# A routed feed-forward kernel with 67 token slots in place of 68

## The chip, the cores and the metric

The kernel runs on one core of one Trainium2 chip. The metric is the device time of one execution in microseconds (us); the kernel before took 1117.71 us, the median of 3 runs between 1116.94 and 1118.95.

## The reference

The input is 8192 tokens (32 sequences of 256) of 128 numbers. Three layers follow one another, each added to its input:

```python
x = x + 0.5 * ffn(layernorm(x))
x = x + attention(layernorm(x))     # 16 heads of 8, a block mask
x = x + 0.5 * ffn(layernorm(x))     # the same weights as the first
```

The feed-forward layer is routed. A token goes to the one of 4 groups with the highest macro score, and there through both of the group's 2 experts, each of 256 hidden units: `silu(x @ gate) * (x @ up)`, weighted by the token's scores, and then `@ down`. So each token needs one group's 512 gate columns, 512 up columns and 512 down rows.

## The kernel before, in words

Each feed-forward layer is a pass of two parts, `sort(r)` and `ffn(r)`, with r = 0 before attention and r = 1 after it. The passes are written five times over, once for each engine, and the engines meet only at semaphores; within an engine the order is the order of the source.

**The slots.** The tokens are put in order of their group, and each group begins at a multiple of 128, so that a slot of 128 places holds tokens of one group. A slot is a gather of 128 rows, a product with one group's weights and a scatter of 128 rows. `SLOTS = NT + GROUPS` (L32) is 64 + 4 = 68. Places that hold no token carry a row number beyond the table, and the gather and the scatter skip them.

**The sort.** VectorE finds the groups and each token's place (L997 to L1052). Then 16 steps turn token-to-place into place-to-token. In each, VectorE writes two one-hot tiles (L1061: `slot_hot` of SLOTS x 4 bf16 numbers and `place_hot` of 128 x 4), ScalarE and GpSimd multiply `slot_hot` by the token's partition and tile number (L743, L583), and TensorE adds the four products into one bank (L1342). The tiles have four buffers each. All of them lie in one stretch of SBUF (L271 to L277), one behind another, so that the buffers of `slot_hot` and `slot_num` are SLOTS x 4 x 2 bytes apart. Then VectorE works out each slot's group (L1071 to L1075) and its row numbers `ids` (L1080 to L1083).

**The slot loop.** `slot_loop` (L357) goes through the slots with an index u from 0 to RING - 1 = 11. The first round has only HEAD = SLOTS % RING slots, which take the last HEAD indices of the ring (u = 4 to 11 before); then come whole rounds. A slot's index chooses its place in the ring of gathered rows, and its parity w = u % 2 chooses the half of each double buffer (`sn`, `snT_hi`, `snT_lo`, `silu`, `hid`, `hidT`, and the banks of gate, up and the hidden transposes).

In each body TensorE makes the gate product of slot s (three matmuls of 512 columns, L1367 to L1369), transposes the hidden tile of slot s - 1 (four, L1378), makes the up product of slot s (three more, through the same lines), transposes the input of slot s + 2 (L1362), and makes the down product of slot s - 1 (L1413). At u = 0 the order differs: the hidden transposes stand ahead of the gate product, and the weight offsets are loaded anew. ScalarE copies the transposes and does the silu (L759, L763). VectorE normalises slot s + 3 (L1094), splits slot s + 1 into a high and a low half (L1101, L1106), multiplies (L1146) and adds the result to the input row (L1153); in pass 0 it takes the new row's statistics too (L1112, L1117).

GpSimd issues the gathers and scatters. It first gathers the slots of the short round (L615), and then in each body waits for a slot's result, scatters it (L606), and gathers the slot that is AHEAD = 8 further on (L609, L599). When SP has seen every scatter of pass 0 (L436 to L438), it loads the rows for attention (L473).

Of the kernel before, what the change touches and what calls it, by code (L numbers as in the profile page):

```python
# [21 lines left out]
P = 128  # L22
BATCH, SEQ, C = 32, 256, 128
TOK = BATCH * SEQ
NT = TOK // P
HEADS, HD = 16, 8
BLK = 64
GROUPS, EXPERTS = 4, 2
EF = EXPERTS * 256
FCH = EF // P  # L30
NLOG = GROUPS + GROUPS * EXPERTS
SLOTS = NT + GROUPS  # L32
RING = 12
AHEAD = 8
HEAD = SLOTS % RING
ROW = C + 4
MEAN, RSTD, W0 = C, C + 1, C + 2
XROW = C + 2
# [21 lines left out]
def macaron(nc, x, wq, bq, wk, bk, wv, bv, wo, bo, attn_scale, macro_w, micro_w, gate_w, up_w, down_w, out,  # L60
            row_dram, x1_dram, part_dram):
    with ExitStack() as ctx:
        def sb(name, shape, dt=F32):
            return ctx.enter_context(nc.sbuf_tensor(name, shape, dt))
# [13 lines left out]
        group_no = sb("group_no", [P, NT, GROUPS])  # L78
        slot_row = sb("slot_row", [P, SLOTS])
        wq_s = sb("wq_s", [P, C])  # L80
# [16 lines left out]

        rows = sb("rows", [P, NT, ROW])
        logits = sb("logits", [P, NT, NLOG])
# [4 lines left out]
        pos_in = sb("pos_in", [P, NT], BF16)  # L104
        ids = sb("ids", [P, SLOTS], I32)
        r_max = sb("r_max", [P, NT])
# [10 lines left out]
        pos_i = sb("pos_i", [P, P, INV], I32)  # L117
        slot_f = sb("slot_f", [P, SLOTS])
        slot_group = sb("slot_group", [P, SLOTS], I32)

# [144 lines left out]
        up_raw = ffn_space[:, 0:GROUPS * EF]  # L265
        slot_rows = prob1[:, :, :].rearrange("p h q -> p (h q)")[:, 0:RING * ROW].rearrange("p (u c) -> p u c", c=ROW)
        sort_space = prob0[:, :, :].rearrange("p h q -> p (h q)")
# [3 lines left out]
        hot_space = k_stack[1][:, :, :, :].rearrange("p u h t -> p (u h t)")  # L271
        hot_at = [0, HOTS * INV * P, HOTS * INV * (P + SLOTS), HOTS * INV * (P + 3 * SLOTS)]
        place_hot = hot_space[:, hot_at[0]:hot_at[1]].rearrange("p (w c u) -> p w c u", w=HOTS, u=INV)
# [83 lines left out]
        def slot_loop(eng, body):  # L357


            last = (SLOTS - HEAD) // RING  # L360
            for u in range(RING - HEAD, RING):
                body(0, u)
# [7 lines left out]
        def slot_stages(i, u):  # L370
            s = HEAD + RING * (i - 1) + u
            return s, dict(
# [8 lines left out]
        def loads(r, i, u):  # L381

            whole = (SLOTS - HEAD) // RING
            if u >= RING - HEAD:
                return r * (whole + 1) + i
# [16 lines left out]
        def _(sp):  # L402
# [33 lines left out]
            def all_scattered(r):  # L436
                for u in range(RING):
                    sp.wait_ge(f_scat[u], 16 * loads(r, (SLOTS - HEAD) // RING + 1, u))  # L438

# [67 lines left out]
        def _(pool):  # L507
# [83 lines left out]
            def ffn(r):  # L591
                last = (SLOTS - HEAD) // RING

                def fetch(i, u):

                    s, _ = slot_stages(i, u)
                    if s < SLOTS:
                        wait(pool, f_scat[u], 16 * loads(r, i, u))
                        g.indirect_dma_start(slot_rows[:, u, :], None, row_dram[r][:, :],  # L599
                                             bass.IndirectOffsetOnAxis(ap=ids[:, s:s + 1], axis=0),  # L600
                                             bounds_check=TOK - 1, oob_is_err=False).then_inc(f_load[u], 16)

                def body(i, u):
                    s, _ = slot_stages(i, u)
                    pool.wait_ge(f_out, r * SLOTS + s + 1)
                    g.indirect_dma_start(FFN_DST[r][:, :], bass.IndirectOffsetOnAxis(ap=ids[:, s:s + 1], axis=0),  # L606
                                         slot_out[:, u, 0:FFN_COLS[r]], None, bounds_check=TOK - 1,
                                         oob_is_err=False).then_inc(f_scat[u], 16)
                    fetch(i + (u + AHEAD) // RING, (u + AHEAD) % RING)  # L609

                pool.wait_ge(weights_lo, 1)
                step(g.memset(slot_rows[:, :, :], 0.0))
                pool.wait_ge(inv_ids, r + 1)
                pool.wait_ge(rows_out, 16 * 8 * (r + 1))
                for u in range(RING - HEAD, RING):  # L615
                    fetch(0, u)
                for u in range(RING - HEAD, RING):
                    body(0, u)
                for i in range(1, last + 1):
                    for u in range(RING):  # L620
                        body(i, u)
# [305 lines left out]
        def _(dve):  # L927
# [157 lines left out]
            def ffn(r):  # L1085
                first_n = r * SLOTS

                def norm(s, u, i):

                    n = first_n + s  # L1090
                    dve.wait_ge(f_load[u], 16 * (loads(r, i, u) + 1))
                    wait(dve, f_snT, n - 1)
                    row = slot_rows[:, u, :]
                    v_.tensor_scalar(sn[:, u % 2, :], row[:, 0:C], row[:, MEAN:MEAN + 1], row[:, RSTD:RSTD + 1],  # L1094
                                     ALU.subtract, ALU.mult).then_inc(f_sn, 1)

                def high_half(s, w):
                    n = first_n + s
                    dve.wait_ge(f_snT, n + 1)
                    wait(dve, f_up, n - 1)  # L1100
                    v_.tensor_copy(snT_hi[:, w, :], SNT[:, 0:P]).then_inc(f_hi, 1)  # L1101

                def low_half(s, w):
                    n = first_n + s
                    dve.wait_ge(f_hi, n + 1)
                    v_.tensor_tensor(snT_lo[:, w, :], SNT[:, 0:P], snT_hi[:, w, :].bitcast(F32),  # L1106
                                     ALU.subtract).then_inc(f_lo, 1)

                def statistics(s, u):

                    wait_apart(dve, f_sum, first_n + s + 1)
                    v_.bn_stats(stats[:, u, :], slot_out[:, u, 0:C]).then_inc(f_stats, 1)  # L1112

                def complete(s, u):

                    wait_apart(dve, f_stats, first_n + s + 1)
                    v_.bn_aggr(slot_out[:, u, MEAN:RSTD + 1], stats[:, u, :]).then_inc(f_out, 1)  # L1117

                norm(0, RING - HEAD, 0)
                norm(1, RING - HEAD + 1, 0)  # L1120
                high_half(0, 0)
                low_half(0, 0)
                norm(2, RING - HEAD + 2, 0)

                def body(i, u):
                    s, has = slot_stages(i, u)
                    n = first_n + s
                    w = u % 2
                    two_before = has["prev2"] and r == 0
                    if has["nxt"]:  # L1130
                        high_half(s + 1, 1 - w)
                    if two_before:
                        statistics(s - 2, (u - 2) % RING)
                    if has["nxt"]:
                        low_half(s + 1, 1 - w)
                    if has["nxt3"]:
                        norm(s + 3, (u + 3) % RING, i + (u + 3) // RING)
                    if two_before:
                        complete(s - 2, (u - 2) % RING)
                    if has["cur"]:  # L1140
                        dve.wait_ge(f_silu, n + 1)
                        dve.wait_ge(f_up, n + 1)
                        wait(dve, f_hT, n - 1)
                        for e in range(EXPERTS):
                            h = slice(e * 256, (e + 1) * 256)
                            ins = v_.scalar_tensor_tensor(hid[:, w, h], silu[:, w, h], slot_rows[:, u, W0 + e:W0 + e + 1],  # L1146
                                                          UP[w][:, h], ALU.mult, ALU.mult)
                        ins.then_inc(f_h, 1)
                    if has["prev"]:
                        p = (u - 1) % RING  # L1150
                        dve.wait_ge(f_y, n)

                        v_.tensor_tensor(slot_out[:, p, 0:C], slot_rows[:, p, 0:C], Y[:, 0:C],  # L1153
                                         ALU.add).then_inc(f_sum if r == 0 else f_out, 1)

                slot_loop(dve, body)
                if r == 0:
                    statistics(SLOTS - 1, RING - 1)
                    complete(SLOTS - 1, RING - 1)
# [141 lines left out]
        def _(pe):  # L1301
# [53 lines left out]
            def ffn(r):  # L1355
                first_n = r * SLOTS

                def transpose_in(s, w):
                    n = first_n + s
                    pe.wait_ge(f_sn, n + 1)  # L1360
                    wait(pe, f_lo, n)
                    t_.transpose(SNT[:, 0:P], sn[:, w, :], ident[:, :]).then_inc(f_snT, 1)  # L1362
# [55 lines left out]

                pe.wait_ge(rt_pos, r + 1)
                pe.wait_ge(weights_lo, 2)  # L1420
                transpose_in(0, 0)
                transpose_in(1, 1)
                slot_loop(pe, body)

            def bank_a(use):
# [243 lines left out]
```

## Time and profile before

| | us |
|---|---|
| median of 3 runs | 1117.71 |
| lowest, highest | 1116.94, 1118.95 |
| the profiled execution's own time | 1117.81 |
| its span | 1116.0 |
| TensorE matmul busy in it | 925.1 |
| VectorE busy | 789.0 |
| GpSimd busy | 602.0 |
| ScalarE busy | 551.2 |

The span goes from the first to the last instruction of the program; the execution's own time is 1.81 us longer. Busy times are of one profiled execution. An engine that is busy for most of the span is not for that the bound of every stage: the kernel has a router, two sorts, two slot loops and an attention stage one after another, and each has its own.

### The profile page before, as it was taken

The numbers are of one execution on the slowest core, as the hardware profiler recorded it, in microseconds if no ns is written. First come the engines' busy times: TensorE is split into PE (matmuls) and PEld (weight loads), VectorE is DVE, ScalarE is ACT, GpSimd is POOL, SyncE is SP. The second block draws the span as 40 slices with busy tenths as digits, with TensorE's granted clock in tenths as the row PEclk, the third lists the DMA queues.
The fourth block names the chain that finished last, engine by engine and source line by source line (L and its number), as shares of the span: only waits on it lengthen the run. The fifth ranks groups of instructions, "written<-read, shape, count | busy, mean of one in ns | idle before, by whom it ended". The sixth has DMA issues, their size and how long they took to land.

```text
span 1116.0 us, 25900 instructions
## 1 busy us (share of the span) xinstructions
PE 925.1 (83%) x7836; PEld 693.4 (62%) x7836; DVE 789.0 (71%) x3880; ACT 551.2 (49%) x1348; POOL 602.0 (54%) x746
## 2 busy tenths in 40 slices
PE   7736999999936888988888888888884399999996
PEld 7724888888713555665565655556552278888884
DVE  5595666666656788888888888888875855556553
ACT  5432334333312577776676767676672333333332
POOL 4045666666431566665655555665331566666662
PEclk9999999999955999999999999999996589999998
DMA  9074111111085334434443333344300611111110
GB/s 276 1 156 107 43 43 47 46 42 45 23 206 134 98 92 111 117 103 114 111 106 106 98 102 98 93 112 109 94 3 0 158 42 43 42 43 46 44 40 15
DMA packets 77995, 92.40 MB, mean 83 GB/s; under 512 B 9412, under 2 KB 68492, under 8 KB 72616
## 3 DMA queue, kind: packets, MB, share of 16 engines
q1 hardware_dynamic: 69160, 73.62, 25.4%
q0 software_dynamic: 8704, 17.13, 5.6%
q8 instruction: 70, 1.15, 0.4%
q14 instruction: 61, 0.50, 0.1%
HBM read 58.88 MB, written 30.22 MB: 80 GB/s over the span
## 4 chain that ended last, share of the span: by engine, by line
PE 54%; DVE 23%; ACT 9%; DMA 6%; issue 5%; POOL 1%; SPq 1%; POOLq 0%; ACTq 0%; DVEq 0%
PE bank L1413 11%; DVE bank L1180 10%; PE bank L1367 6%; PE bank L1369 6%; PE bank L1368 5%; PE bank L1378 5%; ACT prob L854 4%; DMA q_stack<-negmaxT 4%; PE bank L1437 3%; DVE k_stack L1061 3%; PE bank L1499 2%; DVE maxs L1180 2%; PE bank L1318 2%; PE bank L1483 2%; PE bank L1442 2%
## 5 line engine op out<-in xcount | busy, mean ns | idle before, releaser
L1180 DVE CUSTOM_DVE_ANT_0 bank<-bank,mask_qk 128x256 f32<-128x256 f32 (+1 forms) x1024 | 331.4, 392 | 83.9 <-PE bank L1462 78.9
L655 POOL TENSOR_SCALAR_AFFINE_SELECT prob<-prob 128x512 f32<-128x512 f32 x256 | 158.6, 635 | 205.4 <-ACT prob L854 205.0
L854 ACT ACTIVATE prob<-bank 128x512 f32<-128x512 f32 x384 | 219.4, 606 | 44.7 <-PE bank L1478 28.9
L1146 DVE SCALAR_TENSOR_TENSOR ffn_space<-ffn_space,prob,bank 128x256 f32<-128x256 f32 x272 | 118.6, 478 | 146.0 <-ACT ffn_space L763 142.9
L759 ACT COPY ffn_space<-bank 128x256 f32<-128x256 f32 x272 | 88.0, 376 | 251.1 <-PE bank L1378 251.1
L599 POOL DMA_INDIRECT prob<-token_rows,ids x136 | 140.0, 1030 | 48.0 <-issue 44.3
L1413 PE MATMUL bank<-down_s,ffn_space 128*128 x1088 | 153.7, 285 | 1.3 <-ACT ffn_space L759 1.3
L1413 PEld LDWEIGHTS bank<-down_s,ffn_space 128*128 128x128 f32 x1088 | 131.9, 191 | 24.2 <-issue 22.0
L1180 DVE DVE_READ_ACCUMULATOR2_ANT maxs<- 128x1 f32 x1024 | 146.0, 143 | 0.0
L1478 PE MATMUL bank<-q_stack,k_stack 98*128 98x256 bf16 x512 | 100.1, 278 | 13.3 <-DMA q_stack<-negmaxT 12.5
L1462 PE MATMUL bank<-k_stack,q_stack 96*128 96x256 bf16 x512 | 98.0, 285 | 11.7 <-DMA k_stack<-qk_parts 9.3
L606 POOL DMA_INDIRECT x<-norm_space,ids x68 | 68.9, 1014 | 59.5 <-DVE norm_space L1117 32.1
L606 POOL DMA_INDIRECT out<-norm_space,ids x68 | 68.9, 1013 | 57.7 <-issue 31.9
L763 ACT ACTIVATE ffn_space<-bank 128x512 f32<-128x512 f32 x136 | 83.7, 615 | 28.5 <-PE bank L1369 28.5
L1378 PE MATMUL bank<-ident,ffn_space 128*128 128x128 f32 x544 | 82.6, 275 | 4.4 <-DVE ffn_space L1146 4.4
L1499 PE MATMUL bank<-prob,v_aug 128*32 128x256 f32 x1024 | 82.1, 393 | 3.8 <-POOL prob L655 0.8
L1378 PEld LDWEIGHTS bank<-ident,ffn_space 128*128 128x128 f32 x544 | 67.2, 141 | 24.0 <-DVE ffn_space L1146 7.3
L1478 PEld LDWEIGHTS bank<-q_stack,k_stack 98*128 98x128 bf16 x512 | 45.7, 104 | 45.7 <-issue 20.3
L1483 PE MATMUL bank<-q_stack,k_stack 98*128 98x128 bf16 x512 | 51.7, 225 | 26.7 <-ACT prob L854 24.2
L1367 PE MATMUL bank<-gate_hi,snT_hi 128*128 x136 | 66.5, 489 | 3.9 <-DVE snT_lo L1106 2.2
L1462 PEld LDWEIGHTS bank<-k_stack,q_stack 96*128 96x128 bf16 x512 | 45.6, 100 | 32.1 <-DVE maxs L1180 11.9
L1367 PE MATMUL bank<-up_hi,snT_hi 128*128 x136 | 64.8, 476 | 0.0
(179 smaller groups left out, 1850.2 us busy)
## 6 DMA issues: line engine op xcount, KB each, us to landing
q_stack<-qk_parts SPq DMA_DIRECT2D x32, 576.0 KB
k_stack<-qk_parts SPq DMA_DIRECT2D x96, 192.0 KB
qk_parts<-ffn_space SPq DMA_DIRECT2D x64, 192.0 KB, 2.3
token_rows<-rows SPq DMA_DIRECT2D x16, 528.0 KB, 8.8
rows<-x SPq DMA_DIRECT2D x8, 520.0 KB, 7.2
rows<-in_x SPq DMA_DIRECT2D x8, 512.0 KB, 7.1
prob<-token_rows,ids POOLq DMA_INDIRECT x136, 2.6
x<-norm_space,ids POOLq DMA_INDIRECT x68, 2.3
```

The lines of the kernel that those rows point to most:

```text
L599: g.indirect_dma_start(slot_rows[:, u, :], None, row_dram[r][:, :], bass.IndirectOffsetOnAxis(ap=ids[:, s:s + 1], axis=0), bounds_check=TO ...
L606: g.indirect_dma_start(FFN_DST[r][:, :], bass.IndirectOffsetOnAxis(ap=ids[:, s:s + 1], axis=0), slot_out[:, u, 0:FFN_COLS[r]], None, bound ...
L655: g.affine_select(out=some, in_=some, compare_op=ALU.is_ge, fill=0.0, base=0, pattern=[[0, 4], [1, P]], channel_multiplier=-1).then_inc(pr ...
L854: s_.activation(dst, src[:, :], ACT.Exp).then_inc(st_free, 1)
L1146: ins = v_.scalar_tensor_tensor(hid[:, w, h], silu[:, w, h], slot_rows[:, u, W0 + e:W0 + e + 1], UP[w][:, h], ALU.mult, ALU.mult)
L1180: ins = v_.tensor_tensor_reduce(src[:, j * keys:(j + 1) * keys], src[:, j * keys:(j + 1) * keys], mask_qk[:, 0:keys], 1.0, LEAST, ALU.add, ...
L1367: t_.matmul(dst[:, :], snT_hi[:, w, :], hi[:, col], start=True, stop=False)
L1378: ins = t_.transpose(HT[1 - w][:, c * P:(c + 1) * P], hid[:, 1 - w, c * P:(c + 1) * P], ident[:, :])
L1413: ins = t_.matmul(Y[:, 0:C], hidT[:, 1 - w, c * P:(c + 1) * P], down_s[:, bass.ds(before + c * P, P)], start=(c == 0), stop=(c == FCH - 1))
L1462: ins = t_.matmul(dst[:, j * SEQ:(j + 1) * SEQ], q_stack[r][0:KMAX, u, h, 0:P], k_stack[r][0:KMAX, u, h, :], start=True, stop=True)
L1478: ins = t_.matmul(dst[:, j * SEQ:(j + 1) * SEQ], k_stack[r][0:KROWS, u, h, P:SEQ], q_stack[r][0:KROWS, u, h, :], start=True, stop=True)
L1499: t_.matmul(dst[:, 0:SEQ], v_aug[:, 2 * u + 1, h, :], prob1[:, h % 8, :], start=(k == 0), stop=False, skip_group_check=True)
```

## The change

`SLOTS` becomes (8192 + 4 x 127) // 128 = 67, the most slots that 8192 tokens in four groups can fill. HEAD becomes 7, so that the short round takes u = 5 to 11, and the first slot falls on an odd index. `FIRST_W` is that index's parity, 1 here; VectorE's first high and low half and TensorE's first two input transposes take their buffer halves from it. GpSimd's start gathers the 7 slots of the short round and, in the new lines, AHEAD - HEAD = 1 more. Before, HEAD and AHEAD were both 8.

```diff
-SLOTS = NT + GROUPS
+SLOTS = (TOK + GROUPS * (P - 1)) // P
 HEAD = SLOTS % RING
+FIRST_W = (RING - HEAD) % 2
...
                 for u in range(RING - HEAD, RING):
                     fetch(0, u)
+                for u in range(AHEAD - HEAD):
+                    fetch(1, u)
                 for u in range(RING - HEAD, RING):
                     body(0, u)
...
                 norm(0, RING - HEAD, 0)
                 norm(1, RING - HEAD + 1, 0)
-                high_half(0, 0)
-                low_half(0, 0)
+                high_half(0, FIRST_W)
+                low_half(0, FIRST_W)
...
-                transpose_in(0, 0)
-                transpose_in(1, 1)
+                transpose_in(0, FIRST_W)
+                transpose_in(1, 1 - FIRST_W)
                 slot_loop(pe, body)
```

Every tile and loop whose length is written with SLOTS follows: `ids`, `slot_row`, `slot_f` and `slot_group` have 67 columns, `slot_hot` 67 x 4 numbers, each of the inverse's matmuls 134 columns, and the buffers in the shared stretch are 536 bytes apart instead of 544.

## Rows read from the trace of the kernel before

**Rows 1.** The page, TensorE's busy tenths in 40 slices of the span

```profile
PE   7736999999936888988888888888884399999996
```

**Rows 2.** Stretches: length, busy us (instructions) PE, PEld, DVE, ACT, POOL, clock, DMA

```profile
100.30:306.10 205.80, 200.04 (x1279) 166.73 (x1277) 134.85 (x532) 78.10 (x203) 129.22 (x127) 1.00 0.15 41
306.10:332.00 25.90, 10.50 (x16) 3.43 (x16) 13.58 (x43) 4.22 (x8) 6.42 (x10) 0.54 0.81 201
...
900.00:1106.20 206.20, 201.33 (x1282) 167.94 (x1280) 121.16 (x399) 78.10 (x203) 129.69 (x128) 0.99 0.15 41
```

**Rows 3.** The chain that ended last, in the second slot loop: start, us, what

```profile
1088.72 0.24 PE bank L1367
...
1089.43 0.44 PE bank L1378 x4
...
1090.67 0.97 PE bank L1413 x8
```

**Rows 4.** Timeline of TensorE, the down products: start, us, instruction, count

```profile
126.05 1.12 PE L1413 MATMUL bank<-down_s,ffn_space 128*128 x8
...
155.17 1.13 PE L1413 MATMUL bank<-down_s,ffn_space 128*128 x8
159.57 1.15 PE L1413 MATMUL bank<-down_s,ffn_space 128*128 x8
...
927.21 1.12 PE L1413 MATMUL bank<-down_s,ffn_space 128*128 x8
...
956.33 1.13 PE L1413 MATMUL bank<-down_s,ffn_space 128*128 x8
```

**Rows 5.** Timeline of GpSimd, two scatters of pass 0, with its idle time before

```profile
107.43 1.02 POOL L606 DMA_INDIRECT x<-norm_space,ids  x1 [0.49 <-issue]
...
298.55 0.98 POOL L606 DMA_INDIRECT x<-norm_space,ids  x1 [1.92 <-DVE norm_space L1117]
```

**Rows 6.** Timeline of the sort's steps in pass 0

```profile
67.32 0.30 DVE L1061 TENSOR_TENSOR k_stack<-iota,pos_slot 128x272 bf16<-128x272 bf16 x1
...
69.68 0.75 POOL L583 TENSOR_TENSOR k_stack<-k_stack,tile_no 128x272 bf16<-128x272 bf16 x1 [0.23 <-DVE k_stack L1061]
...
70.67 0.75 POOL L583 TENSOR_TENSOR k_stack<-k_stack,tile_no 128x272 bf16<-128x272 bf16 x1 [0.24 <-DVE k_stack L1061]
70.85 0.73 DVE L1061 TENSOR_TENSOR k_stack<-iota,pos_slot 128x272 bf16<-128x272 bf16 x1
```

**Rows 7.** Lines of the first sort by form: count, busy us, mean ns, idle

```profile
L1061 DVE TENSOR_TENSOR k_stack<-iota,pos_in 128x512 bf16<-128x512 bf16 x16 | 6.6, 412 | 0.0
...
L986 DVE TENSOR_TENSOR logits<-logits,rows 128x768 f32<-128x768 f32 x1 | 1.0, 953 | 0.0
...
L1034 DVE TENSOR_TENSOR pv_s<-prob,bank 128x256 f32<-128x256 f32 x1 | 0.4, 421 | 0.0
```

**Rows 8.** The multiplication's line, both sorts: ns min/median/max, first and last start

```profile
L583 POOL TENSOR_TENSOR k_stack<-k_stack,tile_no x32: 749/753/758, 67.7 to 886.0; 128x272 bf16<-128x272 bf16 x32
```

**Rows 9.** Timeline of GpSimd, an addition at the start of attention

```profile
316.54 1.26 POOL L625 TENSOR_TENSOR rows<-rows,bo_s 128x512 f32<-128x512 f32 x1 [8.02 <-DVE norm_space L1167]
```

**Rows 10.** Timeline of the end of the first sort

```profile
82.72 0.63 DVE L1071 TENSOR_SCALAR slot_f<-slot_row,base 128x68 f32<-128x68 f32 x1
...
83.24 1.47 POOL L612 MEMSET prob<- 128x1584 f32 x1
...
84.03 0.72 DVE L1075 TENSOR_SCALAR slot_group<-slot_f 128x68 int32<-128x68 f32 x1
...
85.42 0.20 DVE L1082 TENSOR_SCALAR slot_f<-slot_f 128x68 f32<-128x68 f32 x1
```

**Rows 11.** The scatter line in the last stretch: ns min/median/max, landing us

```profile
L606 POOL DMA_INDIRECT out<-norm_space,ids x1: 980/980/980, 1104.6 to 1104.6; - x1
...
DMA to landing us min/median/max: 2.1/2.1/2.1
```

**Rows 12.** DMA issues by line: count, median us from issue to landing

```profile
out<-norm_space,ids POOLq DMA_INDIRECT x68, 2.3
```

## The prediction

> **What bounds the kernel now.** I began with the page's slices, because the change touches only the sorts and the slot loops. TensorE's row stands at 8 or 9 tenths in most of them and at 9 throughout two stretches of some seven slices [rows 1]. The reader is to see that its 925.1 us of 1116.0 say nothing yet: the attention stage between them has other limits. The view of stretches gives each slot loop alone: in pass 0 TensorE is busy 200.04 of 205.80 us at full granted clock, in pass 1 201.33 of 206.20, while GpSimd, the next, is busy 129 [rows 2].
>
> Busy matmuls need not be the bound, so I went on to the chain that ended last. Inside the second loop it consists of TensorE alone: six products of 512 columns at 0.23 or 0.24 us, four hidden transposes in 0.44, an input transpose in 0.11, a down product in 0.97 (one row of each but the input transpose stands in [rows 3]). That makes 6 x 0.233 + 0.44 + 0.11 + 0.97 = 2.92 us for a slot.
>
> The timeline confirms it. The down products of ten slots in pass 0 lie between 126.05 and 155.17, 2.912 us apart, and of ten in pass 1 between 927.21 and 956.33, 2.912 too [rows 4]. The next one in pass 0 comes 4.40 us later (155.17 to 159.57): there u is 0, the hidden transposes stand ahead of the gate product, and TensorE waits for them. I count five such longer periods in either loop.
>
> GpSimd could be a second bound, since a scatter and a gather take 1.02 us each and leave little of 2.91. But near the end of pass 0, when no gathers are left, it sits 1.92 us idle before each scatter, waiting for the slot's result [rows 5], and the spacing of the down products there is still 2.91. So TensorE sets the pace, and GpSimd follows.
>
> **What goes.** One slot of each pass. Which one? By the reference's inputs the groups of pass 0 hold 2088, 1762, 2108 and 2234 tokens, 17 + 14 + 17 + 18 = 66 slots; in pass 1 2075, 1675, 2389 and 2053, 17 + 14 + 19 + 17 = 67. The last slot of 68 was thus always empty, yet TensorE went through it like any other. In the loop's order the short round shrinks from eight indices to seven, and the five whole rounds and the closing body at u = 0 stay. So a period of the ordinary kind leaves, none of the longer ones: 2 x 2.912 = 5.82 us. All of it is on the path, because the start of a pass (8 gathers, two transposes, the first gate product) and its end (the last result, its scatter, the wait for it) are the same instructions as before.
>
> **The gathers at the start.** Before, 8 slots were gathered ahead of the first body, and 7 + 1 are now, in the same order; each body then gathers 8 ahead as before. Counted in slots nothing moves in GpSimd's queue, and SP's queue is untouched. The value is nothing. Without the new line the eighth slot would never be gathered. The buffer parities only swap names.
>
> **The sorts.** A step of the sort lasts 0.99 us (69.68 to 70.67): GpSimd's multiplication takes 0.75 and starts 0.24 after the last one's end, because VectorE's next one-hot tile, 0.30 us when alone, lasts 0.73 beside the multiplication and ends 0.16 after it [rows 6]. This pair is the path, so shorter tiles pay. A multiplication has 268 numbers in place of 272. The multiplications have a median of 0.753 us [rows 8]. If that is all per number, 4 fewer give 0.753 x 4/272 = 11 ns; if it is all fixed, nothing. From 272 to the addition of 512 numbers in 1.26 us [rows 9] the slope is 0.507/240 = 2.1 ns, hence 8.5 ns for four. For VectorE the rows of 272 and 512 bf16 numbers, 0.301 and 0.412 us [rows 6, 7], give 0.46 ns per number, 2 ns. I take 10.5 ns on each of 2 x 16 steps, 0.33 us, between bounds of 0 and 0.41. The shorter inverse matmuls and the other rows of 67 columns save a nanosecond each, beside other work: nothing.
>
> **The ends of the passes.** In pass 1 the last slot is now a real one, with 5 tokens. Its scatter before shows 0.980 us on GpSimd and 2.1 us to landing [rows 11], and the empty slot's scatter behind it shows the same two numbers. So nothing is added; the upper bound is the difference to the median of all scatters to the output, 2.3 us [rows 12], 0.2 us.
>
> **The sum.** -5.82 - 0.33 = -6.15. The profiled execution took 1117.81 us, 1.81 more than its span, and 0.10 more than the median; 1117.81 - 6.15 = 1111.66, and measured against the median 1111.6.
>
> **Two unknowns, priced from both sides.** First, 67 is odd. At the end of the sort VectorE's L1071 and L1075 take 0.63 and 0.72 us, where L1082, of the same length, takes 0.20 [rows 10]. L1075 ends at 84.75, as GpSimd's fill ends at 84.71: it stood waiting for a shared resource. If an odd length made it leave that resource alone, L1075 would give back 0.72 - 0.20 = 0.52 us and L1071 up to 0.43 more, the row numbers come earlier by as much, and I price it at 0.75 per pass. If odd lengths were merely slower, by half of the float32 pace below, 67 x 0.52 ns = 0.035 us is lost in each of three instructions, 0.1 us per pass. No row has an odd length, so I take no change. The Trainium skill, "Advanced Engine Details and Errata", section "2x-2p Requirements", says that such an instruction uses both ports, the second of which GpSimd shares, if the largest dimension is even in source and destination, or odd and equal in both. By that rule the waiting stays and the sum is unchanged; if only even lengths counted, the sum would be 1.5 us lower.
>
> Second, the one-hot buffers now lie 536 bytes apart, no longer a multiple of 32. VectorE's bf16 rows move at 0.46 ns per number, its float32 rows at (0.953 - 0.421)/512 = 1.04 [rows 7]. Should the bf16 tile fall to the float32 pace, the 0.16 us behind the multiplication grow by 268 x 0.58 = 0.155. The multiplications of all four buffers last 0.749 to 0.758 us before [rows 8], whether the buffer begins at a multiple of 64 bytes or only of 32, so I see no sign of such a step and take nothing. The skill's page "VectorE: DVE Perf Modes", section "Mode 2x_1P", asks for 16-bit numbers, a step of one and a start at a multiple of 4 bytes; 536 is one, and by that rule the pace is kept.
>
> **The rivals.**
> - *VectorE leaves the shared resource* (for: its two instructions clearly wait; against: nothing in the rows makes length matter): 1111.6 - 1.5 = 1110.1. Chance 0.06.
> - *The bf16 pace is lost* through the 536-byte steps: 32 x 0.155 = 5.0 us back, 1116.6, no change by measure. Chance 0.03.
> - *GpSimd's multiplication slows on the buffers that begin off 32 bytes*, and the kernel becomes slower. Buffers 1 to 3 are 24 of the 32 steps. It decides from 6.15/24 = 0.26 us per step; priced at the addition's 1.26 us, 0.51 more, it costs 12.2, and the time is 1123.8. For: this multiplication is half the path of the sort; against: the spread of 9 ns over buffers above. Chance 0.02.
> - *TensorE's clock gives it back.* At the start of attention the granted clock is 0.54 over 25.9 us [rows 2], and it rises at some moment after TensorE resumes. If there and at the start of the second loop it rose later by one slot's worth of work, at half speed that costs 2.9 us each; 1111.6 + 2 x 2.9 = 1117.4, no change. TensorE's idle stretches keep their length, which speaks against. Chance 0.05.
>
> **How the numbers follow.** The forecast, 1111.6, has 0.84. What a measurement of this kernel can tell from no change is about 0.2%, 2.2 us; the runs before spread over 2.0 us, for reasons that the change leaves alone. The forecast alone lies within 1110.3 to 1113.2. For 8 in 10 I take 1109.8 to 1114.0, which holds the first rival and a part of a late clock, and leaves out the others. Faster: the forecast, the first rival and a part of a late clock, 0.92; no change 0.06; slower 0.02.
>
> **What would show it.** Right: 67 gathers and scatters per pass; the down products still 2.91 us apart; each slot loop some 2.9 us shorter; a step of the sort 0.98 us; L1075 still ending with the fill; the same stretch from the last scatter to the end. Wrong: a step of more than 1.0 us, a sixth longer period, a gap in TensorE's row at the first body (a slot gathered too late), or a later rise of the clock after either loop.

## The result, and the profile after

The changed kernel took 1107.66 us, the median of 7 runs between 1106.00 and 1113.44; the kernel before, run beside it, 1118.51 us (7 runs, 1116.18 to 1124.07). The ratio is 0.9922, with a 95% interval of 0.9893 to 0.9952. The forecast was 1111.6 us with a range of 1109.8 to 1114.0: the direction was right, and the gain was larger than the range allowed. The profiled execution of the changed kernel took 1106.53 us, 1.73 more than its span.

The page of the kernel after: TensorE's busy tenths and its granted clock in 40 slices of the span, to be set beside [rows 1].

```profile
PE   7736999999935888888888888888884389999996
...
PEclk9999999999955999999999999999996589999998
```

The two stretches of 9 are still the slot loops. Their lines changed by 1 to 3 in number (L1413 is now L1416, L583 is L584, L1061 is L1064).

The view of stretches of the kernel after, columns as in [rows 2]; each loop's stretch is cut at the same events as there. The third line is attention, from the issue of pass 0's last scatter to the first one-hot tile of the second sort.

```profile
100.69:303.40 202.71, 197.19 (x1257) 164.15 (x1255) 132.74 (x523) 76.85 (x200) 127.10 (x125) 1.00 0.15 41
303.40:329.30 25.90, 10.50 (x16) 3.43 (x16) 13.62 (x43) 4.22 (x8) 6.45 (x11) 0.55 0.81 201
304.16:863.83 559.67, 446.87 (x4930) 294.29 (x4930) 444.44 (x2652) 346.14 (x822) 282.72 (x397) 0.93 0.39 103
892.01:1095.31 203.30, 198.55 (x1265) 165.16 (x1264) 120.31 (x394) 76.95 (x200) 128.24 (x127) 1.00 0.15 41
```

Loop 0 fell from 205.80 to 202.71 us, loop 1 from 206.20 to 203.30, and the first 26 us of attention look as before: 10.50 us of TensorE in 25.90 at a clock of 0.55. The down products, TensorE's timeline, answer to [rows 4]:

```profile
126.27 1.15 PE L1416 MATMUL bank<-down_s,ffn_space 128*128 x8
129.21 1.12 PE L1416 MATMUL bank<-down_s,ffn_space 128*128 x8
...
919.24 1.12 PE L1416 MATMUL bank<-down_s,ffn_space 128*128 x8
...
945.45 1.12 PE L1416 MATMUL bank<-down_s,ffn_space 128*128 x8
```

From 919.24 to 945.45 there are nine periods, 2.912 us each, the pace of before. Five longer periods of 4.4 us are still in either loop.

The sort, GpSimd's timeline, and then its multiplication's line (ns min/median/max), against [rows 6, 8]:

```profile
69.62 0.75 POOL L584 TENSOR_TENSOR k_stack<-k_stack,tile_no 128x268 bf16<-128x268 bf16 x1 [0.23 <-DVE k_stack L1064]
70.60 0.75 POOL L584 TENSOR_TENSOR k_stack<-k_stack,tile_no 128x268 bf16<-128x268 bf16 x1 [0.23 <-DVE k_stack L1064]
...
L584 POOL TENSOR_TENSOR k_stack<-k_stack,tile_no x32: 741/747/750, 67.7 to 878.9; 128x268 bf16<-128x268 bf16 x32
```

A step takes 0.98 us in place of 0.99, and the multiplication 747 ns in place of 753. The end of the sort, against [rows 10]:

```profile
83.06 1.47 POOL L613 MEMSET prob<- 128x1584 f32 x1
...
83.85 0.73 DVE L1078 TENSOR_SCALAR slot_group<-slot_f 128x67 int32<-128x67 f32 x1
```

L1078 ends at 84.58 and the fill at 84.53: with an odd length it still waits for the fill's end.

So the stages that the change touches gave what was forecast for them: the two sorts 0.15 and 0.14 us, the two loops 3.09 and 2.90. That is 6.3 us. The profiled executions differ by 11.28. Attention, which the change does not touch, supplies most of the rest: by the same two events it lasted 563.96 us before (first line below, of the kernel before) and 559.67 after.

```profile
306.86:870.82 563.96, 452.20 (x4930) 299.75 (x4930) 445.69 (x2653) 345.66 (x822) 283.04 (x397) 0.92 0.38 102
```

VectorE and ScalarE are busy for as long as before. TensorE makes the same 4930 matmuls in 446.87 us instead of 452.20, at a granted clock of 0.93 instead of 0.92. The question for the experiments was why.

### The profile page after: what moved, and what is told of

Its sections match the earlier page's. It is cut to its first block, busy times and chain, and to the rows that moved or that the text cites. A ratio compares the mean times of both kernels' runs of the same rounds, so it can differ in the third digit from the quotient of the medians.

```text
span 1104.8 us, 25756 instructions
## 1 busy us (share of the span) xinstructions
PE 913.9 (83%) x7798; PEld 682.6 (62%) x7798; DVE 783.8 (71%) x3866; ACT 549.2 (50%) x1342; POOL 597.4 (54%) x742
## 4 chain that ended last, share of the span: by engine, by line
PE 54%; DVE 23%; ACT 10%; DMA 6%; issue 5%; POOL 1%; SPq 1%; POOLq 0%; ACTq 0%; DVEq 0%
PE bank L1416 11%; DVE bank L1183 10%; PE bank L1370 6%; PE bank L1372 6%; PE bank L1371 5%; PE bank L1381 5%; ACT prob L857 4%; DMA q_stack<-negmaxT 4%; PE bank L1440 3%; DVE k_stack L1064 3%; DVE maxs L1183 2%; PE bank L1502 2%; PE bank L1321 2%; PE bank L1486 2%; PE bank L1445 2%
## 5 line engine op out<-in xcount | busy, mean ns | idle before, releaser
L1416 PE MATMUL bank<-down_s,ffn_space 128*128 x1072 | 151.5, 284 | 1.3 <-ACT ffn_space L762 1.3
L1416 PEld LDWEIGHTS bank<-down_s,ffn_space 128*128 128x128 f32 x1072 | 129.9, 191 | 24.3 <-issue 22.5
L1183 DVE DVE_READ_ACCUMULATOR2_ANT maxs<- 128x1 f32 x1024 | 142.1, 139 | 0.0
```

Of the source, the lines that this page charges most:

```text
L1183: ins = v_.tensor_tensor_reduce(src[:, j * keys:(j + 1) * keys], src[:, j * keys:(j + 1) * keys], mask_qk[:, 0:keys], 1.0, LEAST, ALU.add, ...
L1416: ins = t_.matmul(Y[:, 0:C], hidT[:, 1 - w, c * P:(c + 1) * P], down_s[:, bass.ds(before + c * P, P)], start=(c == 0), stop=(c == FCH - 1))
```

## The experiments

Four theories stand in the expectations. **D**: the change is worth what the stages show, 6.1 to 6.5 us, and the rest is the clock in attention, which differs from one execution to the next whatever the program. **T**: attention starts 2.7 us earlier, and that moment suits it. **M**: the slots are worth more than a period each. **C**, formed later: with a slot's instructions gone, attention's instructions lie elsewhere in each engine's program, and that alters how attention runs. **Q** concerns an experiment on one kind of transfer in attention: it lands when the DMA engines have time for it, whichever queue issues it.

For these experiments attention needs a few words. It goes through 16 pairs of sequences, numbered from 0, each in two halves. For each half ScalarE copies the negative maxima of the scores out of a bank (`negmaxT`), and a transfer, two issues of 8 KB, takes them into `q_stack`, where TensorE's next products need them. The stack loads bring the other rows of `q_stack` and `k_stack` from memory.

### The changed kernel again

> The kernel after, unchanged, for more runs and a second profile. Theory D (draw): the removed slots are worth 6.1 us, and the other 4 to 5 us of the measured gain come from TensorE's clock in the attention stage, which falls and rises at other moments in each execution, whatever the kernel. Then more runs of both kernels mix: the kernel before sometimes shows some 1112 us, the kernel after often 1112, and the ratio of all runs moves towards 1 - 6.1/1118 = 0.9945. Theory T (timing): attention is shorter in most executions because it now begins 2.7 us earlier and meets the clock otherwise. Then the medians stay near 1107 and 1118, ratio 0.990 to 0.992.

Measured: 1109.47 us (9 runs, 1106.85 to 1113.86), ratio 0.9937 [0.9917, 0.9956]. The same program had this attention in its profiled execution (view of stretches):

```profile
303.35:868.20 564.85, 451.02 (x4930) 298.96 (x4930) 445.04 (x2653) 346.31 (x822) 283.58 (x397) 0.92 0.39 102
```

564.85 us against 559.67 with not one instruction changed: 5.2 us come and go by themselves. So two profiled executions say little about attention, and the 4.3 us by which it seemed to gain may be nothing of the change's.

What comes and goes can be seen in short stretches. First two of the kernel before, then two of the kernel after at the same places of the work (length, busy times, then the clock):

```profile
383.20:386.60 3.40, 3.40 (x22) 2.60 (x26) 1.90 (x9) 0.96 (x2) 1.04 (x2) 0.51 0.04 10
806.40:809.80 3.40, 3.40 (x25) 2.81 (x22) 3.37 (x27) 2.00 (x5) 1.51 (x3) 0.52 0.01 2
```

```profile
378.50:381.90 3.40, 3.28 (x50) 2.27 (x50) 2.74 (x16) 0.96 (x2) 1.14 (x2) 1.00 0.04 9
797.30:800.70 3.40, 3.06 (x29) 2.34 (x30) 2.59 (x18) 2.40 (x5) 1.22 (x2) 1.00 0.00 0
```

In the first stretch TensorE gets through 22 matmuls at half the clock (1.2 of 2.4 GHz) where it makes 50 at the full one. The kernel before has three such falls (383, 776 and 806 us); the changed kernel's first profile has none between the rise at 354 and the long one at 838 (847 in the kernel before), which belongs to attention's end; its repetition has four (355, 649, 772, 803). I estimate from these three executions that a fall costs 1.3 us: 564.85 - 4 x 1.3 = 559.65, where the one without falls stands (559.67), and 563.96 - 3 x 1.3 = 560.06. The figure is rough: a third profile of the changed kernel (again67b below), 562.52 us with three falls, gives 558.6.

What stands ahead of the fall at 806 is a wait. TensorE's timeline, kernel before, and then kernel after at the same step, idle time in brackets:

```profile
804.88 0.39 PE L1478 MATMUL bank<-q_stack,k_stack 98*128 98x256 bf16 x2 [2.12 <-DMA q_stack<-negmaxT]
```

```profile
797.46 0.39 PE L1481 MATMUL bank<-q_stack,k_stack 98*128 98x256 bf16 x2 [0.88 <-DMA q_stack<-negmaxT]
```

The transfer waited for is that of pair 14's second half. It is the next on SP's queue behind the pair's stack loads, 2.3 MB that were issued from 787.29 to 793.4 in the kernel before; at its own issue, at 799.94, the DMA engines are still busy (share 0.51 from 799.9 to 802.0). The second of its two issues landed after 4.3 us in the first case and after 3.0 in the second, and only in the first did the clock fall.

### The moment, and the clock at attention's entry

```diff
+                sp.dma_start(pause[:, :], attn_scale.to_broadcast([P, 1])).then_inc(paused, 16)
+                sp.wait_ge(paused, 16)
                 for c in range(8):
                     sp.dma_start(rows[:, 8 * c:8 * c + 8, 0:XROW],
```

> The kernel after with one small transfer of 512 bytes waited for on SP ahead of attention's loads, some 2 to 3 us, so that attention begins as late as with 68 slots. D: the runs lie 2 to 3 us above those of the kernel after sent beside it, with the same spread, and the attention stage from its first load on is drawn from the same lengths. T: attention goes back to its old length, and the runs lie 7 to 8 us above.

Measured: 1111.78 us (12 runs, 1108.96 to 1116.54), ratio 0.9955 [0.9937, 0.9974]. By means it is 2.2 us over the kernel without the pause (plus or minus 2.1, a 95% interval, as in all that follow), and the pause itself took 2.5 us in its trace. Attention's first load was issued at 308.38, where 68 slots have 309.04 and 67 slots 306.33, and the kernel lost nothing beyond the pause. T had expected 7 to 8 us. That speaks against T.

The next pair keeps TensorE multiplying, with results that nobody reads, where it otherwise stands idle at the start of a pass and at attention's entry:

```diff
+            def hold(dst, count):
+                for _ in range(count):
+                    t_.matmul(dst[:, :], onesb[:, :], iota[:, :, :].rearrange("p c u -> p (c u)"), start=True, stop=True)
...
+                hold(STB[0], 46)
                 xn_transposes(0)
```

> The kernel after with matmuls that nothing reads, put into TensorE's idle stretches: 22 and 14 ahead of the two slot loops, 46 ahead of attention, and 2 to 34 at the waits of attention's start, so that the granted clock is full there. D: the clock is what varies, so the time falls by 4 to 10 us below the kernel after, and the spread of the runs shrinks below 4 us. T: shorter too, but by as much as the clock gives; this run alone doesn't tell them apart, its difference to the next one does.

> The kernel before (68 slots) with the same filling matmuls. D: with the clock held at attention's start the difference to 67 slots with the same filling is the slots' own, 6.1 us, within 1 us. T: with the clock held nothing depends on the moment either, so also about 6; a difference of 9 us or more would speak for a gain in attention that has nothing to do with the clock (theory M: shorter tiles help attention itself).

Measured: 1109.53 us (8 runs, ratio 0.9939 [0.9918, 0.9960]) with 67 slots, 1116.80 us (12 runs, ratio 1.0001 [0.9983, 1.0019]) with 68. The first 46 us of attention, first of the kernel with fillers, then of the changed kernel's repetition:

```profile
303.90:350.00 46.10, 35.23 (x157) 15.80 (x155) 24.41 (x106) 4.22 (x8) 11.14 (x15) 0.89 0.70 178
```

```profile
303.90:350.00 46.10, 19.27 (x59) 7.59 (x60) 26.25 (x114) 4.59 (x9) 10.46 (x15) 0.50 0.70 178
```

The clock there went from 0.50 to 0.89, and the changed kernel did not become faster: by means the difference to its repetition is 0.3 us (plus or minus 2.3), where D had expected a gain of 4 to 10. That this stretch waits for its loads (DMA share 0.70 in both) would explain it. If the low clock at attention's entry costs anything, it is no more than these runs can tell. The two kernels with fillers differ by 6.7 us (plus or minus 2.1), which agrees with the stages' price, as D expected of this pair.

### The change without attention

```diff
-            attention()
```

on every engine, with the waits that take its place: this pair computes the two passes without the attention layer between them, so its output is not the reference's.

> The kernel after without its attention stage: the router's logits serve both passes, and pass 1 begins when pass 0's scatters have landed; the output is not the reference's. The run takes some 540 us. D: nothing is left that draws, apart from the moment at which the clock rises at the start of a loop (some 0.6 us), so the runs lie within 2 us of one another. M (the removed slots are worth more than their loop periods): no different in this run alone, the difference to the next one tells.

> The kernel before without its attention stage, in the same way. D: 6.2 us longer than with 67 slots, within 0.8: 2 x 2.95 for the loops and 2 x 0.15 for the sorts. M: 8 us or more, as the 28 and 16 runs of the whole kernels give between their means (1117.5 and 1109.7).

Measured: 561.17 us (5 runs, 560.93 to 561.84) and 567.70 us (5 runs, 567.30 to 568.48). The difference is 6.53 us, in runs that spread over 1.2 at most. This is the price of the change in the stages it touches; the forecast for it was 6.15. M, which needed 8 us or more here, falls with it. The traces of whole kernels agree: over twelve profiled executions with 67 slots the loops, from the first down product to the last scatter's issue, took 202.66 and 202.08 us on average, over four with 68 slots 205.69 and 205.18; that is 3.03 and 3.10, and with the sorts 6.4.

### The maxima on a queue of their own

ScalarE, which writes the maxima, sends them for the first halves of the last two pairs on its own queue:

```diff
+                            if u == 1 and n + 1 >= PAIRS - 2:
+                                act.wait_ge(a_free, use_nm(n + 1, 0) + 1)
+                                for part in range(2):
+                                    act.dma_start(q_stack[1 - r][KMAX + part:KMAX + part + 1, 0, :, :],
```

> The kernel after with the transfer of the negative maxima for the last two pairs issued by ScalarE on its own queue, right behind the copy that makes them, in place of SP's queue, where it stands behind 1.2 MB of stack loads. D: the landing at the last two pairs falls from 2 to 4.3 us to below 2.8, TensorE's wait there to below 1.2 us, its clock no longer falls there; the median is 1 to 3 us lower than that of the kernel after and the runs spread less. Rival Q: the 16 DMA engines are what the transfer waits for, whichever queue issues it: landing and clock as before, and ScalarE's two issues cost 1 to 2 us.

> The kernel before with the same edit. D: between 5 and 7.5 us longer than own67. Q: the same difference, with the wider spread of the kernels as they were.

Measured: 1105.81 us (6 runs, 1104.51 to 1106.44), ratio 0.9906 [0.9882, 0.9930], with 67 slots; 1117.0 us (12 runs, 1111.74 to 1118.17), ratio 1.0006 [0.9989, 1.0024], with 68. The same edit on both kernels leaves a gap of 11 us between them, where the stages give 6.4 and D had expected 5 to 7.5. D alone has to call that luck, so I formed C, and repeated the pair beside a test of it.

> The 67-slot kernel with ScalarE's own queue for the maxima of the last two pairs, once more, beside the same kernel of before and beside the three that follow. Its median was 1105.81 us (1104.51 to 1106.44), 5.4 us below a time that carries the whole gap of 6.2 from the kernel of before alone. Theory D (the change is worth 6.2 to 6.5 us, the rest is the clock in attention, which differs from execution to execution): it comes back anywhere from 1105 to 1110, according to how many falls of the clock its executions have. Theory C (in the 67-slot program the engines' instructions lie elsewhere, and that settles how attention runs): 1105 to 1107 again.

Measured: 1107.99 us (6 runs, 1104.54 to 1112.0), ratio 0.9912 [0.9884, 0.9940].

> The 68-slot kernel with ScalarE's own queue for the last two pairs, once more: it gave 1117.0 us (1111.74 to 1118.17). Theory D: the gap to the 67-slot kernel with the same queue is 6.2 to 6.5 us plus the difference in falls, anywhere from 5 to 10, and it is not the 11 of the call before. Theory C: 10 to 11 us again.

Measured: 1118.48 us (12 runs, 1115.33 to 1121.12), ratio 0.9995 [0.9978, 1.0012]. The gap is 10.5 us again, which D did not expect. By their ratios (0.9906, 0.9912) the two runs with 67 slots can't be told from the changed kernel (0.9922, 0.9937, and 0.9913 below), and with 68 slots the edit brings nothing.

About the wait ahead of the fall at 806 the edit says little, because it does not move that transfer: pair 14's second half still goes by SP. The kernel with the own queue, SP's and TensorE's timelines, and then TensorE's of its repetition:

```profile
793.07 2.13 SPq L468 DMA_DIRECT2D q_stack<-negmaxT  x2
...
796.53 0.39 PE L1486 MATMUL bank<-q_stack,k_stack 98*128 98x256 bf16 x2 [0.64 <-DMA q_stack<-negmaxT]
```

```profile
797.93 0.39 PE L1486 MATMUL bank<-q_stack,k_stack 98*128 98x256 bf16 x2 [1.52 <-DMA q_stack<-negmaxT]
```

In the repetition the clock fell at 800. The four issues that do go by ScalarE landed after 1.8 to 2.7 us in three of the four runs, which D had expected, and after up to 6.1 us in the fourth; so whether the queue or the DMA engines make such a transfer late, as Q has it, is not settled.

> The 67-slot kernel with ScalarE's own queue for the first half's maxima of every pair, none left behind the stack loads on SyncE's queue. Theory: the falls of the clock that follow a late landing of the maxima go, those near 355, 649 and 742 us as well as the last two; one fall is some 1.3 us, and the run with the last two pairs alone had one such fall left (354 us): 1103 to 1106 us, attention at 558 to 560. Rival: 14 more issues and waits stand on ScalarE, which makes the exponentials, and nothing is gained: 1106 or more.

The same for the first half of every pair but the first. Measured: 1117.65 us (12 runs, 1116.18 to 1123.11), ratio 0.9996 [0.9978, 1.0015], and a miss for the theory. There was not one fall between 353 and 851 us, as expected, and still attention took 570.5 us. ScalarE's timeline shows the price (ACTq is the issue):

```profile
471.93 0.36 ACT L804 COPY negmaxT<-bank 32x256 bf16<-32x256 bf16 x1 [0.29 <-PE bank L1457]
472.32 1.17 ACTq L916 DMA_DIRECT2D q_stack<-negmaxT  x2
473.54 0.60 ACT L855 ACTIVATE prob<-bank 128x512 f32<-128x512 f32 x1 [1.25 <-PE bank L1489]
```

Two issues hold ScalarE for 1.17 us, and it stands 1.25 us without other work ahead of the next exponential, where the kernels without this issue have 0.63. From copy to copy of the maxima, most stretches with an issue last 17.64 us where they last 17.03 otherwise, and three of them 19.75 to 19.98. What was gained in falls was more than lost in issues.

### Waiting instructions in the place of the slot's

The program text of attention comes behind that of the first loop, so a slot that goes moves all of it forward. Here instructions are put back that only wait for what happened long ago, at a place where TensorE stands idle for 11 us anyway: 30 on TensorE, 10 on VectorE, 5 on ScalarE and 4 on GpSimd:

```diff
             ffn(0)
+            for _ in range(60):
+                pe.wait_ge(const_done, 1)
             attention()
```

(two waits make one instruction: the traces count 25805 instructions with all four engines' waits and 25756 without, which is 49), and the like on the other three engines. For VectorE, ScalarE and GpSimd these are the numbers that a slot has in the traces. TensorE's 30 fall short: the kernel before has 25900 instructions, so a slot of one pass has 72, and 53 of them are TensorE's (19 matmuls, 19 weight loads and 15 others). So its attention was moved back by a part of a slot only.

> The 67-slot kernel with ScalarE's own queue, and between the first pass and attention as many instructions that only wait for what has long been there as the removed slot took from each engine's program: 30 on TensorE, 10 on VectorE, 5 on ScalarE, 4 on GpSimd. With them attention's instructions lie where the 68-slot program has them. Theory C: attention is then as in the 68-slot program, so 3 to 4 us over the row without them, near 1110. Theory D: within 1 us of the row without them (the waits stand where the engines wait for attention's loads).

Measured: 1113.32 us (12 runs, 1109.88 to 1118.18), ratio 0.9956 [0.9938, 0.9973]. That is 5.6 us (plus or minus 2.8, by means) over the same kernel without the waits, run beside it. D expected less than 1. The last four runs, on one chip, ask whether that holds for the changed kernel itself and which engine it is.

> The changed kernel once more, unaltered, on the chip of the three that follow, so that they can be set against it. 1107.7 and 1109.5 us were its medians so far: 1107 to 1111 by either theory.

Measured: 1109.17 us (6 runs, 1106.78 to 1112.01), ratio 0.9913 [0.9882, 0.9945].

> The changed kernel with the 30, 10, 5 and 4 waiting instructions between the first pass and attention (TensorE, VectorE, ScalarE, GpSimd), no own queue. Theory C (where attention's instructions lie settles how it runs): 3 to 5 us over the unaltered kernel of this call, near 1113, with the first fall of the clock some 76 us after the last scatter's issue, as in the runs of 68 slots. Theory D (the clock's falls are drawn anew in each execution, whatever the program): within 1.5 us of the unaltered kernel.

Measured: 1113.14 us (12 runs, 1108.74 to 1115.57), ratio 0.9943 [0.9924, 0.9962]; by means 3.6 us (plus or minus 2.1) over the unaltered kernel, where C had expected 3 to 5 and D less than 1.5.

> The changed kernel with the 30 waiting instructions on TensorE alone, where that engine stands idle for 11 us. If it is TensorE's program whose position counts: as the row with all four engines. If another engine's: as the unaltered kernel, within 1.5 us.

Measured: 1111.18 us (12 runs, 1109.0 to 1116.8), ratio 0.9930 [0.9910, 0.9950]; 2.5 us over (plus or minus 2.1), between the two outcomes that were expected.

> The changed kernel with the waiting instructions on VectorE (10), ScalarE (5) and GpSimd (4), none on TensorE. If it is one of theirs whose position counts: as the row with all four. If TensorE's: as the unaltered kernel, within 1.5 us. Whichever shows 17.32 us between the sixth pair's two copies of the maxima, in place of 17.03, has the position of the 68-slot program there.

Measured: 1109.50 us (6 runs, 1108.41 to 1111.60), ratio 0.9921 [0.9891, 0.9951]; 0.5 us over (plus or minus 2.1).

The waits take no time where they stand: the first copy of the maxima comes 45.26 us after the last scatter's issue with all four engines' waits and 45.35 without any. The loss is in attention, which took 566.09 us with the waits and 562.52 without (these two executions). The view of stretches shows one part of it. First the kernel with the waits, then the unaltered one, after the same matmuls:

```profile
380.10:386.90 6.80, 6.75 (x54) 4.75 (x55) 3.41 (x19) 1.54 (x3) 1.17 (x2) 0.50 0.28 70
```

```profile
378.70:385.50 6.80, 6.38 (x80) 4.88 (x79) 5.33 (x33) 3.94 (x11) 1.42 (x3) 1.00 0.34 82
```

With the waits the clock falls here, some 76 us after the last scatter's issue. It does so too in three of the four profiled executions with 68 slots and in the kernel with the own queue and the waits, but in one only (the kernel with fillers) of the ten others with 67 slots. In all sixteen profiled executions with attention, with a fall there or without, TensorE has just waited 1.23 or 1.24 us for VectorE, with the same matmuls ahead of that, so the wait alone does not decide it.

This fall lies in the stretch where the kernels differ in a lasting way, from the first copy of the maxima to the fourth. ScalarE's timeline, the two copies, with the waits and then without:

```profile
348.81 0.36 ACT L808 COPY negmaxT<-bank 32x256 bf16<-32x256 bf16 x1 [20.14 <-PE bank L1460]
...
400.29 0.35 ACT L808 COPY negmaxT<-bank 32x256 bf16<-32x256 bf16 x1
```

```profile
349.29 0.36 ACT L806 COPY negmaxT<-bank 32x256 bf16<-32x256 bf16 x1 [20.35 <-PE bank L1454]
...
395.53 0.35 ACT L806 COPY negmaxT<-bank 32x256 bf16<-32x256 bf16 x1
```

That is 51.48 us against 46.24. With 68 slots the stretch took 49.57, 49.26 and 51.25 us (47.45 with the fillers), with the own queue and the waits 51.17, and in the other 67-slot executions 46.3 to 47.2 (48.49 with the fillers). So of what attention gained by the change some 3 us stand here (a mean of 50.0 against 46.9, without the fillers). The waits on TensorE alone (47.02) and on the other three (46.82) don't show the loss, in one execution each.

A second part is a fixed one. ScalarE's timeline, two copies of the maxima that follow each other: kernel before, then the unaltered changed kernel, the waits on all four engines, on TensorE alone, and on the other three:

```profile
506.34 0.36 ACT L803 COPY negmaxT<-bank 32x256 bf16<-32x256 bf16 x1 [0.29 <-PE bank L1451]
523.65 0.35 ACT L803 COPY negmaxT<-bank 32x256 bf16<-32x256 bf16 x1
```

```profile
501.33 0.36 ACT L806 COPY negmaxT<-bank 32x256 bf16<-32x256 bf16 x1 [0.28 <-PE bank L1454]
518.37 0.35 ACT L806 COPY negmaxT<-bank 32x256 bf16<-32x256 bf16 x1
```

```profile
505.08 0.36 ACT L808 COPY negmaxT<-bank 32x256 bf16<-32x256 bf16 x1 [0.28 <-PE bank L1460]
522.39 0.35 ACT L808 COPY negmaxT<-bank 32x256 bf16<-32x256 bf16 x1
```

```profile
500.99 0.36 ACT L806 COPY negmaxT<-bank 32x256 bf16<-32x256 bf16 x1 [0.28 <-PE bank L1454]
518.02 0.34 ACT L806 COPY negmaxT<-bank 32x256 bf16<-32x256 bf16 x1
```

```profile
500.28 0.36 ACT L808 COPY negmaxT<-bank 32x256 bf16<-32x256 bf16 x1 [0.28 <-PE bank L1460]
517.60 0.35 ACT L808 COPY negmaxT<-bank 32x256 bf16<-32x256 bf16 x1
```

The distances are 17.31, 17.04, 17.31, 17.03 and 17.32 us. In the stretch with 0.28 more, TensorE's scores begin at the same moment but the exponential that reads them begins 0.28 later. Every profiled execution with 68 slots has it, none with 67 has it unless the waits are put on VectorE, ScalarE and GpSimd, and the waits on TensorE alone do not bring it. It is small, but it is the same in every profiled execution, so it marks a program as a fingerprint does. The larger part of the loss is something else, since the waits on the other three engines bring the fingerprint and only 0.5 us. With waits ahead of attention that take no time where they stand, both kernels tried take longer, and the traces put the loss into attention: that much is shown. That they do it by moving attention's instructions, as C has it, fits, and is argued. Which engine brings the larger part is not settled. TensorE's waits seem to bring more than half and the others' little, but their intervals overlap. How a position turns into a later start or a fall of the clock is not shown; the trace has queues that carry instructions (70 and 61 packets), with transfers at other moments in each kernel, and no view ties one of them to a stall. Nor was the reverse tried, 68 slots with attention at the positions of 67.

## Why the prediction missed

- **The loops (-5.82)**: right in kind. Nine periods are still 2.912 us each, no sixth long period came, and no gap at the first body. By the averages the loops gave 6.13; where the 0.31 over two periods lies is not shown.
- **The sorts (-0.33)**: right in kind; 0.29.
- **Odd lengths**: no change, as taken. L1078 still ends with the fill [rows 10], after 0.73 us. The rule of the Trainium skill that the prediction named ("Advanced Engine Details and Errata", "2x-2p Requirements") speaks of the most major dimension longer than one, not of the largest; a row of 67 numbers has only the one, so by the rule its odd, equal length keeps both ports, and the trace agrees. The bf16 tile at 536-byte steps lasts 0.72 and 0.73 us beside the multiplication [rows 6], so the pace was kept, and the rivals on it and on GpSimd's multiplication (747 ns) fall.
- **The ends of the passes**: nothing, as taken; the last three scatters to the output take 980 to 982 ns and land after 2.1 to 2.2 us [rows 11].
- **The sum**: 6.15 forecast, 6.5 measured without attention.

The step that failed is the one from this sum to the time of the whole kernel. "1117.81 - 6.15" holds only if what the change leaves alone keeps its time. Attention, half of the kernel, was put at zero, on two grounds: that "the change touches only the sorts and the slot loops", and that the runs before "spread over 2.0 us, for reasons that the change leaves alone". Both were weak. Those were three runs; the seven of the result spread over 7.9 us. The repeated program shows 5.2 us between two executions' attentions, and the waiting instructions, which add 3.6 and 5.6 us, show that instructions ahead of attention matter to it even when they take no time themselves. The rival on TensorE's clock saw that attention could move, but only at its entry and only to the slower side. The fillers then showed no gain from a higher clock at the entry, within 2.3 us, while the falls inside attention lie further on, where no row of the prediction looked.

With the waits put back, 67 slots give ratios of 0.9956 (with the own queue) and 0.9943, or 4.9 and 6.4 us of 1117.71: the forecast, within their intervals. Over 22 runs of the unaltered kernel the mean is 1109.5 us. The result of 1107.66 is below that mean by 1.9, so part of its distance from 1111.6 is luck, the spread of single executions; the mean itself is still below the range. The lasting part, attention's gain, is 2.1 us by that mean, 3.6 by the waits, and some 3 in the stretch from the first copy of the maxima to the fourth. Against the runs of the kernel before beside them, the three sets of runs of the changed kernel gained 9.4, 7.6 and 10.7 us by means, so the size of that part is known to no better than 1.5 to 4.5 us. So D was right that single executions differ by falls of the clock, and wrong that the program has no say in it. Why attention answers to what stands ahead of it stays open.

## What to carry to other kernels

A period count from the stage that a change touches can be right to a few tenths of a microsecond and still miss the kernel's time, when another stage has a clock that falls in some executions and not in others. Ask of such a stage how far it moves by itself (here two executions of one program showed it), and widen the range by that to both sides. To price an edit by itself, leave the noisy stage out of both kernels. To ask whether the program's layout had a part in a gain, put waits that are long satisfied in the place of what was removed, and count the removed instructions in the trace first.

## What the hardware showed that I had not expected

- 49 instructions that only wait for what is long done, ahead of attention, made two kernels 3.6 and 5.6 us slower, though the first copy of the maxima came no later (45.26 and 45.35 us after the last scatter's issue).
- A granted clock of 0.89 in place of 0.50 over the first 46 us of attention changed the time by 0.3 us (plus or minus 2.3).
- Two DMA issues occupy ScalarE for 1.17 us; with 15 such pairs attention took 570.5 us without one fall inside it, longer than with all maxima on the shared queue (559.7 to 564.9 in the changed kernel's three profiles), where the issues landed after 1.8 to 4.7 us.
